# Four graph layers in one kernel: one software pipeline laid out per operation instead of per stage

## The diff under test

Each operation gets a lag of its own (the number of steps after the first in which it works on a pair), a place in its engine's list, and a bank. All five engines' lists are in another order, and the banks are dealt out anew. TensorE's lists reach from lag 0 to 4, those of ScalarE, VectorE and GpSimd to 5, 4 and 5, the DMA queue's to 6. Many waits that another wait covers are gone.

Some of the arithmetic is laid out in another way too:

- stage a: the term of the score that depends on the key row alone is no longer six matmuls of 256 columns into `a_S` (`Wrow`), but a row sum on VectorE (`aR`) and a small exponential that scales the row.
- stage h: the scores come out of TensorE negated and scaled, so that a minimum serves as the exponential's bias, and the scaling of the row maxima on VectorE (`hnmx`) is gone.
- stage k: TensorE multiplies `ks`, broadcast, by the identity, where VectorE used to build `diag`; leaky ReLU and exponential are two exponentials on ScalarE and a maximum on VectorE; the row scaling of `ktr` is done on ScalarE; the last normalization is done on ScalarE.
- stage m: the low part of the transposed input is made on GpSimd, formerly on VectorE.

```diff
-STAGE = {"m": 0, "a": 1, "h": 2, "k": 3}
+LAGS = {
+    "tensor": {0: """mW0 mW1 mA0 mA1""",
+        1: """aXT aG aS aV""",
+        2: """aPV1 aPV0 x2T k0""",
+        3: """k1 q0 q1 S1 S0 v1 v0 T11 T10 T00 T01 PV1 PV0 out1 out0""",
+        4: """kXT y20 y21 ksj y011 y010 kT Ty0 Ty1 TT0 TT1"""},
...
+    "vector": {0: """mL0 mL1 mH1 mH2 mN""",
+        1: """aXlo aR aVlo aH1""",
+        2: """aH2 aN hXlo""",
+        3: """x11 x10 x01 x00 M11 M10 M00 M01 olo1 olo0 hH1 hH2""",
+        4: """hN kXlo ks kylo1 kE kW kylo0 kTlo k1lo0 k1lo1 kH1 kH2"""},
...
 PRODUCTS = [
-    ("h_k0", 4), ("h_k1", 7), ("h_q0", 0), ("h_q1", 4), ("k_xT", 2), ("h_v0", 5), ("a_xT", 7), ("k_y20", 1),
-    ("k_y21", 5), ("h_S0e", 3), ("h_S0o", 6), ("k_sj", 2), ("a_G", 1), ("h_S1e", 4), ("h_S1o", 3), ("a_v", 5),
-    ("k_y010", 1), ("a_S", 7), ("k_y011", 4), ("h_v1", 0), ("m_xW0", 2), ("k_T", 3), ("h_T0e", 7), ("h_T0o", 6),
-    ("h_T1e", 5), ("a_PV0", 0), ("a_PV1", 3), ("h_T1o", 7), ("h_PV0", 6), ("h_PV1", 7), ("m_xW1", 5), ("h_out", 6),
-    ("a_x2T", 0),
+    ("k1", 2), ("q0", 5), ("aPV1", 1), ("aPV0", 3), ("aXT", 6), ("q1", 0), ("m0", 4), ("kXT", 5), ("Se1", 2), ("So1", 1), ("Se0", 3),
+    ("So0", 0), ("m1", 7), ("aG", 5), ("y20", 1), ("y21", 0), ("v1", 6), ("aS", 2), ("v0", 5), ("x2T", 4), ("aV", 3), ("ksj", 2),
+    ("T11", 0), ("T10", 7), ("y011", 6), ("T00", 2), ("T01", 5), ("y010", 0), ("PV1", 7), ("PV0", 2), ("kT", 1), ("k0", 5),
+    ("out", 4),
 ]
...
 # TensorE: key-row term of stage a, and the column scores of stage k
-                    for c in range(C):
-                        product3(b[:, 0:G * N], part(Wrow, every, c), part(xT["a"], every, c), c == 0, False, True)
...
-                    pe.wait_ge(S["k_diag"], made("k"))
-                    for g in range(G):
-                        mm = pe.matmul(bank_of("k_sj")[:, g * N:(g + 1) * N], ones[:], diag[:, g], start=True, stop=True)
+                    pe.wait_ge(S["ks"], n("ksj"))
+                    for g in range(G):
+                        mm = pe.matmul(bank_of("ksj")[:, g * N:(g + 1) * N], ks[:, g, 1:2].broadcast_to([128, 128]), ident[:], start=True, stop=True)
...
 # VectorE: gone
-                    for g in range(G):
-                        last = dve.tensor_scalar(diag[:, g], ident[:], ks[:, g, 1:2], None, ALU.mult)
-                    dve.tensor_scalar(hnmx[:, g, heads], hmx[:, g, heads], -(DH ** -0.5), None, ALU.mult).then_inc(S["h_nmx"], 1)
-                    for g in range(G):
-                        dve.tensor_scalar(kt[:, g], kw[:, g], krden[:, g:g + 1], None, ALU.mult).then_inc(S["k_tr"], 1)
...
 # VectorE: new
+                    for g in range(G):
+                        last = dve.tensor_tensor_reduce(aprod[:, g], x1[:, g], wrow_bc[:], 1.0, 0.0, ALU.mult, ALU.add, ar[:, g:g + 1])
+                    dve.tensor_tensor(kz[:], kl[:], kl5[:], ALU.max).then_inc(S["kE"], 1)
...
 # ScalarE: new
+                    for g in range(G):
+                        act.activation(kl[:, g], bank_of("ksj")[:, g * N:(g + 1) * N], ACT.Exp, bias=ks[:, g, 0:1])
+                        last = act.activation(kl5[:, g], bank_of("ksj")[:, g * N:(g + 1) * N], ACT.Exp, bias=ks5[:, g:g + 1], scale=SLOPE)
+                    for g in range(G):
+                        last = act.activation(kt[:, g], kw[:, g], ACT.Copy, scale=krden[:, g:g + 1])
+                    for g in range(G):
+                        last = act.activation(y[:, g], hh["k"][:, g], ACT.Identity, bias=shift["k"][:, g:g + 1], scale=rstd["k"][:, g:g + 1])
```

More of the change, by code:

```diff
@@ L77 @@
[L77 to L100, removed]
+CLAIMED = {
[7 rows of a table added]
+}
@@ L221, in by_four, with program, gate @@
             return t[:].rearrange("p (m n) -> p m n", m=4)
-        def had(t, stage):
-            return not isinstance(t, int) or t > STAGE[stage]
         block = ctx.enter_context(nc.Block())
+        def program(engine, name, step, setup=None):
+            prologue = DEPTH[name] + 1
+            for t in range(prologue):
+                step(t)
+                if t == 0 and setup:
+                    setup()
+            with engine.Fori(prologue, pairs) as t:
+                step(t)
+            for t in range(pairs, pairs + DEPTH[name]):
+                step(t)
         @block.sync
         def _(sp):
[L232 to L243, removed]
             def load(signal, dst, src):
                 sp.dma_start(dst, src).then_inc(S[signal], 16)
+            def gate():
+                sp.sem_inc(S["gate"], 1)
             def load_weight(signal, dst, src):
@@ L264, in _ @@
[L264 to L284, removed]
+            def setup():
+                load_weight("in_m", wm_in, wm)
+                load_weight("in_p", wq_in, wq)
+                load_weight("in_p", wk_in, wk)
+                load("in_p", vec_in[:], columns)
+                load_weight("in_q", wkv_in, wkvT)
+                load("in_q", kab_col[:], kab.unsqueeze(0).broadcast_to([128, 1]))
+                load_weight("in_a", wv_in, wvT)
+                load_row("in_a", bv_bc[:], bv.unsqueeze(0))
+                load("in_h", wqkv_in, wqkv.rearrange("(c p) (i n) -> p c i n", p=128, i=3))
+                load_weight("in_h", wo_in, wout)
+                load_row("in_h", bout_bc[:], bout.unsqueeze(0))
+                for k in range(HOPS):
+                    load_weight("in_k", wk3_in[:, k], wk3[k])
+                    load_row("in_k", bk3_in[:, k], bk3[k:k + 1, :])
@@ L285, in step, with n, pair, on @@
+            def step(t):
+                def n(op):
+                    return t - LAG[op] + 1
+                def pair(op):
+                    return t - LAG[op]
+                def on(op):
+                    return active(op, t)
+                def later(op):
+                    return not isinstance(t, int) or t > LAG[op]
+                if on("Lx0T"):
+                    if later("Lx0T"):
+                        sp.wait_ge(S["mXlo"], n("Lx0T") - 1)
                     gate()
-                    load_mask(p + 1)
@@ L290, in step @@
                     gate()
-                    load_adj(adj2, "adj2_in", p + 1)
-                if "m" in stages and "m" in more:
-                    sp.wait_ge(S["m_xhi"], t + 1)
+                    sp.dma_start(adj0T[:].rearrange("p g n -> p (g n)"), adjt[pair("LadjT0")]).then_inc(S["LadjT0"], 16)
+                if on("Sy"):
+                    sp.wait_ge(S["yN"], n("Sy"))
                     gate()
-                    sp.wait_ge(S["m_xlo"], t + 1)
+                    sp.dma_start(og[pair("Sy")], y[:]).then_inc(S["Sy"], 16)
@@ L296, in step @@
+                if on("LadjT1"):
+                    if later("LadjT1"):
+                        sp.wait_ge(S["aP"], n("LadjT1") - 1)
                     gate()
[L297 to L300, removed]
+                    sp.dma_start(adj1T[:].rearrange("p g n -> p (g n)"), adjt[pair("LadjT1")]).then_inc(S["LadjT1"], 16)
+                if on("Lmask"):
+                    if later("Lmask"):
+                        sp.wait_ge(S["gM"], n("Lmask") - 1)
@@ L301, in step @@
                     gate()
[L302 to L305, removed]
+                    sp.dma_start(mrow8[:], mrowg[pair("Lmask")].unsqueeze(0).broadcast_to([128, G * N]).rearrange("q (g n) -> q g n", g=G)).then_inc(S["Lmask"], 16)
+                    sp.dma_start(mcol8[:], mcolg[pair("Lmask")]).then_inc(S["Lmask"], 16)
+                if on("Ladj3"):
+                    if later("Ladj3"):
+                        sp.wait_ge(S["kW"], n("Ladj3") - 1)
@@ L306, in step @@
                     gate()
-                    load_adj(adj1T, "adj1T_in", p + 1, adjt)
-                if "m" in stages and "m" in more:
-                    sp.wait_ge(S["m_Ahi"], t + 1)
+                    sp.dma_start(adj3[:].rearrange("p g n -> p (g n)"), adj[pair("Ladj3")]).then_inc(S["Ladj3"], 16)
+                if on("Lx0"):
+                    if later("Lx0"):
+                        sp.wait_ge(S["mH2"], n("Lx0") - 1)
                     gate()
[L311 to L329, removed]
@@ L330, in _ @@
-            sp.wait_ge(S["y_out"], 16 * pairs)
+                    sp.dma_start(x0[:], xg[pair("Lx0")]).then_inc(S["Lx0"], 16)
+            program(sp, "sync", step, setup)
+            sp.wait_ge(S["Sy"], 16 * pairs)
         loads = {"m": 1, "p": 3, "q": 2, "a": 2, "h": 3, "k": 2 * HOPS}
@@ L416, in step @@
-                if "k" in stages:
-                    inv_std("k", made("k"))
-                if "m" in stages:
-                    inv_std("m", made("m"))
-            step(0, stages_at(0))
-            pool.wait_ge(S["in_a"], 16 * loads["a"])
-            step(1, stages_at(1))
-            pool.wait_ge(S["in_h"], 16 * loads["h"])
-            step(2, stages_at(2))
-            step(3, stages_at(3))
-            with pool.Fori(4, pairs) as t:
-                step(t, "mahk")
-            for t in range(pairs, steps):
-                step(t, stages_at(t))
```

(140 more changed lines are left out.)

1264 lines of the change are left out of this document (586 added, 678 removed), and 7 rows, old and new, of the table CLAIMED.

## What the kernel has to compute

```python
x = _layernorm(x + _L0_gnn_ref(x, adj, L0_gnn_W), axis=-1)                     # stage m
x = _layernorm(x + _L1_gnn_ref(x, adj, Wq, bq, Wk, bk, Wv, bv), axis=-1)       # stage a
x = _layernorm(x + _L2_gnn_ref(x, nodemask, adj, adj, W_qkv, W_out, b_out), axis=-1)  # stage h
x = _layernorm(x + _L3_gnn_ref(x, adj, Wv, bv, aw, ab, Wk, bk), axis=-1)       # stage k
# m: agg = adj@x / max(deg, EPS); relu(concat(x, agg) @ W.T)
# a: weight = adj * exp(q k^T), rows divided by their sum; weight @ v
# h: 8 heads; attn = softmax(q k^T / 8, masked) * LA + LG * adj + LD * exp(-adj); attn @ v, then @ W_out + b_out
# k: e = leaky_relu(sj[None] + si[:, None] + ab); T = adj*exp(e) / (rowsum + 1e-12)
#    relu( X Wk0 + (T X) Wk1 + (T T X) Wk2 + biases )
```

## Where the time went without the edit

| of the page of the kernel before | value |
| --- | --- |
| time of the profiled execution | 1215.52 us |
| its span | 1213.6 us, 30771 instructions |
| PE (TensorE matmul) busy | 1122.4 us, 92%, x9012 |
| DVE (VectorE) busy | 1074.1 us, 89%, x4018 |
| ACT (ScalarE) busy | 686.7 us, 57%, x2126 |
| POOL (GpSimd) busy | 425.0 us, 35%, x648 |
| chain of waits that ended last | PE 58%, DVE 31%, issue 7% |
| granted TensorE clock, mean | 0.985 |
| DMA | 48.43 MB, mean 40 GB/s |

### One profiled run, no edit

The page is one execution under the profiler, slowest core; times in us unless marked ns, Lnnn a source line. Parts: engine busy times, 40 slices in busy tenths (PEclk is TensorE's granted clock), DMA queues, the critical chain, the costliest instruction groups (busy, mean ns, idle before and its releaser), DMA issues.

```text
span 1213.6 us, 30771 instructions
## 1 busy us (share of the span) xinstructions
PE 1122.4 (92%) x9012; PEld 1019.1 (84%) x9012; DVE 1074.1 (89%) x4018; ACT 686.7 (57%) x2126; POOL 425.0 (35%) x648
## 2 busy tenths in 40 slices
PE   5799999999999999999999999999999999999884
PEld 5688888888888888988888888888888888898874
DVE  5589999999999999999999999999999999999975
ACT  4456565656566555566555656565556655556651
POOL 2332244343234434234434323433323443422420
PEclk8899999999999999999999999999999999999997
DMA  7111011111011111111101101111101111100000
GB/s 235 32 33 32 28 44 44 36 40 31 26 44 44 43 32 37 29 36 44 44 31 44 31 27 44 44 36 40 31 27 43 44 44 31 38 28 23 19 15 18
DMA packets 53672, 48.43 MB, mean 40 GB/s; under 512 B 13328, under 2 KB 49040, under 8 KB 53648
## 3 DMA queue, kind: packets, MB, share of 16 engines
q1 hardware_dynamic: 53648, 48.14, 13.4%
HBM read 39.73 MB, written 8.39 MB: 40 GB/s over the span
## 4 chain that ended last, share of the span: by engine, by line
PE 58%; DVE 31%; issue 7%; SPq 1%; ACT 1%; DVEq 1%; DMA 1%; POOL 0%; POOLq 0%; ACTq 0%
PE bank L437 14%; PE bank L438 14%; PE bank L439 14%; DVE work L1055 9%; DVE work L1069 5%; PE bank L562 5%; PE bank L548 5%; DVE ktr L1155 4%; PE bank L499 3%; PE bank L531 3%; DVE diag L1105 2%; DVE av_lo L1148 2%; DVE kw L1139 1%; DVE kw L1119 1%; PE bank L684 1%
## 5 line engine op out<-in xcount | busy, mean ns | idle before, releaser
L742 ACT ACTIVATE work<-bank 128x512 f32<-128x512 f32 x320 | 177.3, 603 | 160.8 <-PE bank L439 158.6
L787 ACT ACTIVATE work<-work,hnmx 128x128 f32<-128x128 f32 x512 | 198.7, 393 | 96.9 <-DVE hnmx L1060 96.9
L1069 DVE SCALAR_TENSOR_TENSOR work<-work,hr,mix 128x128 f32<-128x128 f32 x512 | 162.7, 380 | 4.5
L437 PE MATMUL bank<-xT_h_hi,Wqkv_hi 128*128 128x256 f32 x512 | 143.9, 281 | 0.9 <-DVE xT_h_lo L1216 0.9
L438 PE MATMUL bank<-xT_h_lo,Wqkv_hi 128*128 128x256 f32 x512 | 143.6, 280 | 0.0
L439 PE MATMUL bank<-xT_h_hi,Wqkv_lo 128*128 128x256 f32 x512 | 143.5, 280 | 0.0
L1055 DVE CUSTOM_DVE_ANT_0 work<-bank,mneg 128x128 f32<-128x128 f32 x512 | 117.4, 285 | 3.1
L404 POOL TENSOR_TENSOR ap<-ae,adj1T 128x256 f32<-128x256 f32 x32 | 23.6, 738 | 236.7 <-ACT ae L887 236.7
L787 ACT ACTIVATION_READ_ACCUMULATOR work<-work,hnmx 128x1 f32 x512 | 98.3, 192 | 0.0
L437 PEld LDWEIGHTS bank<-xT_h_hi,Wqkv_hi 128*128 128x128 f32 x512 | 96.7, 189 | 1.4 <-DVE xT_h_lo L1216 0.9
L438 PEld LDWEIGHTS bank<-xT_h_lo,Wqkv_hi 128*128 128x128 f32 x512 | 96.7, 189 | 0.0
(11 more groups left out here) (192 smaller groups left out, 3695.1 us busy)
## 6 DMA issues: line engine op xcount, KB each, us to landing
x0T<-in_x_T SPq DMA_DIRECT2D x32, 256.0 KB, 2.8
x<-in_x SPq DMA_DIRECT2D x32, 256.0 KB, 2.7
adj<-in_adj_rows SPq DMA_DIRECT2D x64, 128.0 KB, 2.1
out<-y SPq DMA_DIRECT2D x32, 256.0 KB, 2.2
adj0T<-in_adj_T SPq DMA_DIRECT2D x32, 128.0 KB, 2.3
adj1T<-in_adj_T SPq DMA_DIRECT2D x32, 128.0 KB, 2.1
work<-in_L_gnn_W_qkv SPq DMA_DIRECT2D x1, 1536.0 KB, 8.9
mrow<-in_nodemask SPq DMA_DIRECT2D x32, 32.0 KB, 2.6
```

What stands on the lines that cost most here:

```text
L437: pe.matmul(o, lhs[0], rhs[0], start=first, stop=False, skip_group_check=skip)
L742: return act.activation(dst, src, ACT.Copy)
L787: act.activation(hs[:, g, h], hs[:, g, h], ACT.Exp, bias=hnmx[:, g, h:h + 1], scale=DH ** -0.5, accum_out=hden[:, g, h:h + 1]).then_inc(S[ ...
L1069: last = dve.scalar_tensor_tensor(out=hs[:, g, h], in0=hs[:, g, h], scalar=hr[:, g, h:h + 1], in1=mix[:, g], op0=ALU.mult, op1=ALU.add)
```

## On the chip

Change in run time: -6.1%.

The changed kernel takes 1142.41 us (median of 4 runs, 1141.03 to 1142.79) against 1217.01 us for the kernel before in the same job (1215.75 to 1217.42). The ratio is 0.9387, 95% interval 0.937 to 0.9403. The forecast was 1143 us.

The account below looks back on a forecast made before the run. The prediction took TensorE to bound the full steps, with VectorE close behind. From 1217 us it took off 77 us (32 steps of 2.4 us) and added 3 us for pipeline depth: 1143 us, range 1108 to 1185.

Parts of the forecast that it names:

- In the full steps TensorE bounds the kernel, with VectorE close behind: Full steps before the change: of 36.0 us a step, TensorE is busy 34.4 us and VectorE 33.0 us.
- hidden gaps: TensorE's hand-overs in a step: 1.5 to 2 us idle but counted busy, about 0.5 us of it to be saved.
- The 1.2 us wait for diag goes: TensorE in stage k: its wait for diag, 38.3 us in all or 1.2 us a step, is lost.
- 2.4 us a step: Saving in each full step: 0.7 us work, 1.2 us diag wait, about 0.5 us hidden gaps; 36.0 becomes 33.6 us.
- VectorE falls to about 29 us: VectorE in a full step: without ktr, diag and hnmx, together 3.9 us, it stops being a co-limit.
- ScalarE takes over about 3 us: ScalarE in a full step: about 3 us more work on top of 21, which it can hold.
- Pipeline depth grows by one step, which I price at 3 us: Outside the full steps: one more step of pipeline depth adds 3 us to the kernel's time.
- The rival: Inside a step: late hand-overs from smaller lags stop TensorE, costing 3 us a step, 1235 us; chance of slower 0.08.

## Afterwards

### Why the prediction came out right, and where two of its steps were wrong

The total was right by two errors that cancel, and that is luck. It was forecast as 77 us less from the steps and 3 us more at the ends, 1143 us; measured is 97 us less from the steps and 24 us more at the ends, and the kernel takes 1142.4 us.

Below, the old order is that of the kernel before and the new order that of the changed kernel. `diag` and `ktr` are the two scalings of 128x128 tiles in stage k that the change takes off VectorE.

**The main cause.** The kernel gained because VectorE stopped setting the length of a step. Before, a step took 36.00 us, though TensorE's work fills only about 33.66 us. VectorE was busy for 33.15 us of it, and its waits, none above 0.5 us, filled the rest. All visible idle time of TensorE was for VectorE, at two places, for `diag` and for `ktr`, and between the two the chain of waits ran over VectorE (start and us):

```profile
520.02 0.76 DVE diag L1105
...
531.49 1.77 DVE ktr L1155 x2
533.39 0.41 PE bank L684 x2
```

After, TensorE is busy 300.00 of 300 us, and a step is 32.96 us, with VectorE busy 28.9 us. The 3.04 us fall apart so, by runs:

- 0.70 us is TensorE's own work, six products of 256 columns fewer. Here it counts only once VectorE is out of the way: in the old order with diag and ktr off VectorE, taking the six products away as well (for a row sum on VectorE) made the kernel 8 us slower, 1196.6 us for 1188.6 us.
- 0.46 us is what the heavier arithmetic on VectorE costs even in the new order: with diag, ktr and four small scalings of 128x4 back on VectorE, and six products back on TensorE, a step takes 34.12 us where TensorE's work is 33.66 us.
- the other 1.88 us, 60 us in 32 steps, is what remains between that run and the kernel before. It was not measured alone: that run has the new order and still the rest of the new arithmetic (two exponentials on ScalarE for the leaky ReLU, the row sum, the last normalization and the low part of stage m off VectorE). But the lengths of instructions speak for the order. diag, ktr, the small scalings and the mixing of the heads are the same work in both, and by their mean lengths take 10.2 us of a step before and 8.1 us in that run. These 2.1 us are nearly all that VectorE is less busy there (33.15 to 30.93 us), so the rest of the arithmetic makes hardly a difference to it.

**What the order changes is in good part who runs beside whom.** In the old order, VectorE's `diag` and `ktr` ran while GpSimd worked through its list, and took 769 and 919 ns each. Put back on VectorE in the new order, the same instructions took 371 and 283 ns, and the step did not grow by them at all (32.96 us with and without, 1143.95 us in all). With GpSimd's five bulk operations left out of the old order (the mask, the sum and the product that make the mixing factor, and two additions of a bias), the step fell by 1.71 us to 34.29 us, and the kernel to 1163.0 us. VectorE's busy time fell by 1.92 us and its idle time did not fall, so the gain is its shorter instructions and not earlier signals of GpSimd. Contention of VectorE with GpSimd is thus shown to be worth about 1.7 us of a step in the old order; how much of it is left in the new order was not measured. In the kernel before, VectorE and GpSimd met here (timelines of VectorE and of GpSimd, start and us):

```profile
519.30 1.48 DVE L1105 TENSOR_SCALAR diag<-identity,ks 128x128 f32<-128x128 f32 x2
...
531.41 1.84 DVE L1155 TENSOR_SCALAR ktr<-kw,krden 128x128 f32<-128x128 f32 x2
```

```profile
519.29 0.73 POOL L388 TENSOR_TENSOR adjm_lo<-adj0T,adjm_hi 128x256 fp32r<-128x256 f32 x1
519.97 0.73 POOL L394 TENSOR_TENSOR mix<-exs,m 128x256 f32<-128x256 f32 x1
...
531.18 0.74 POOL L406 TENSOR_TENSOR aP_lo<-ap,aP_hi 128x256 fp32r<-128x256 f32 x1 [0.97 <-ACT aP_hi L742]
531.88 1.29 POOL L411 TENSOR_TENSOR x2b<-x,bout_bc 128x512 f32<-128x512 f32 x1
```

The pair of `diag` ends at 520.78 us, just behind the end of `mix` at 520.70, and the pair of `ktr` at 533.25, behind the end of `x2b` at 533.17.

The Trainium skill, page "SBUF — State Buffer", section "Who interferes with whom", says that VectorE's second pair of SBUF ports is GpSimd's too, and that one instruction holds the pair exclusively. The traces agree: a 128x4 instruction of VectorE that takes 170 ns at another place of the list took 640 ns and ended with the GpSimd addition that was running, while VectorE's minima and maxima over scores in PSUM took 280 to 288 ns on average in every run.

**"In the full steps TensorE bounds the kernel, with VectorE close behind": wrong.** VectorE's list set the step, and TensorE had about 2.3 us to spare in it. The step of the reasoning that failed was to read the engine with the larger busy share (34.4 us a step) as the bound. TensorE's figure holds the gaps that overlapping matmuls hide; its work is about 33.66 us. The prediction had noticed the hidden gaps and estimated 32.5 us, 1.2 us too low, and still didn't draw the conclusion. The chain of waits was the row to go by: it gave VectorE 31% beside TensorE's 58%, and gives it 5% beside 90% now. The Trainium skill, page "Perfetto Trace Analysis", warns at its head that matmul busy time is a bad metric, since matmuls are pipelined; this trace agrees, with 0.28 us recorded for products that start 0.12 us apart.

**"The 1.2 us wait for diag goes": it did, but not because diag left VectorE.** A wait is worth its length only if nothing else becomes late instead. With diag and ktr off VectorE in the old order both waits vanished, 1.96 us a step by the gaps in TensorE's stream, but the step fell only by 0.83 us: TensorE now stood 0.7 us for VectorE's next tile. VectorE, rid of 3.4 us of instructions, was only 0.84 us less busy, since GpSimd's instructions now fell on its other work: the mixing of the heads went from 380 to 464 ns, the 128x4 scaling from 177 to 380 ns.

**"2.4 us a step" (0.7 of work, 1.2 of the diag wait, 0.5 of hidden gaps): the sign and the kind right, the size 0.6 us too small.** The new list leaves no idle time on TensorE at all. So all 1.61 us of visible idle time went and not only the 1.2 us for diag, the wait for ktr being the rest, and 0.73 us of hidden gaps, where 0.5 was estimated; the 0.70 us of work was right. "VectorE falls to about 29 us" was right as a number (28.9) and partly by luck: it counted 3.2 us for diag and ktr, and these two, put back in the new order, made VectorE busy only 0.75 us longer. "ScalarE takes over about 3 us" was a little high (21.1 to 23.3 us).

**"Pipeline depth grows by one step, which I price at 3 us": wrong by 21 us.** The time outside 32 full steps rose from 61.5 to 85.8 us. The last 64 us hold 45.5 us of TensorE's work, hardly other than the 44.1 us before; the loss is at the start. In the first 100 us TensorE is busy 61.7 us, where it was 77.5 us, so 15.8 us of the 24 are idle time there, and the granted clock is 0.79 and 0.86 in its two parts, where it was 0.87 and 0.94. TensorE starts at 10.9 us, and stands still three more times for 7.0 to 8.0 us. With the preparation of the weights moved, most of it behind the first pair's work, the kernel takes 1136.0 us, 6.4 us less. For the other 18 us the traces show chains with too few pairs in flight to fill the gaps; that the larger lags cause them was argued and not tried.

**The rival**, late hand-overs inside a step, didn't occur in the changed kernel, but it is real. When one operand, the low part of stage m's input, was put 3 us too late in VectorE's list, along with the old load, the kernel took 1312.8 us; without that one move it took 1181.8 us. (The prediction's 1235 us for this rival is a slip: 3 us a step on top of its own forecast is 1239 us.)

### What to carry to other kernels

The engine that sets a step is not always the one with the highest busy share: add up the intervals between the starts of its instructions, and look at which engine the chain of waits runs through. Where VectorE and GpSimd both work from SBUF, compare an instruction's mean with its shortest at another place before moving it away; part of its length may belong to its neighbour, and stays behind when it goes. In a pipeline with in-order lists, price the first pairs separately from the full steps, and put preparation behind the first work that doesn't need it.

### What the runs showed of the hardware that was not expected

- A VectorE `tensor_scalar` over 128x4 took 170 ns at one place and 603 ns on average at another, where a GpSimd instruction ran; the 128x128 ones (`diag`, `ktr`) took 283 to 919 ns, by what GpSimd did meanwhile. The penalty moves on when the instruction that is hit goes: removing 3.4 us of instructions from a step made VectorE 0.84 us less busy.
- A wait of 3.0 us a step on TensorE went with a granted clock of 0.96 over 300 us, where the changed kernel, with none, had 1.00: a late operand is paid for a second time. Six of the eight waits in these 300 us went with a stretch at the lower level, 1.2 GHz, about 8% of the 300 us together; the other two did not. Over the whole profile the mean was 0.941 against 0.978.
